# The last output transfer as two halves of 64 partitions, on SyncE and ScalarE

## What was changed

The last piece of the output (h = 1, j = 1, columns 256 to 511 of the row) goes out in two transfers. SyncE issues the one of partitions 0 to 63. ScalarE waits for the count of its own finishing steps, then issues the one of partitions 64 to 127. Both count up the same semaphore, and SyncE's last wait is for ten transfers in place of nine.

```diff
                 else:
                     sp.wait_ge(z_out_a, n - LAST_TWO + 1)
-                sp.dma_start(out_d[h, j, :, a:b], result[:, h, j, a:b]).then_inc(stored, 16)
-            sp.wait_ge(stored, 16 * len(FINALS))
+
+                p = P if n + 1 < len(FINALS) else P // 2
+                sp.dma_start(out_d[h, j, 0:p, a:b], result[0:p, h, j, a:b]).then_inc(stored, 16)
+            sp.wait_ge(stored, 16 * (len(FINALS) + 1))
...
                 nc.scalar.activation(result[:, h, j, a:b], ps[:, bank, a:b], ACT.Identity,
                                      bias=bias[:, j:j + 1]).then_inc(z_out_a, 1)
+            act.wait_ge(z_out_a, 2)
+            act.dma_start(out_d[h, j, P // 2:P, a:b], result[P // 2:P, h, j, a:b]).then_inc(stored, 16)
```

## What the kernel has to compute

```python
# layer 1 (cond): a language bias of 5 goes into the router's logits, no base bias
base = x @ W.T
logits = x @ Wr.T + one_hot(language) * 5.0
gates = sum over top 2 of one_hot(expert) * softmax(top-2 logits)
h = einsum('btd,erd->bter', x, A)
y = base + 2 * einsum('bter,bte,eor->bto', h, gates, B)
# layer 2 (ffn): the same on y, with b_base and its own router
base = y @ W_base.T + b_base
...
out = x + base + 2 * einsum('ter,te,eor->to', y_A, w, B)
```

## Where the time went without the edit

| what | us |
|---|---|
| time, median of three runs | 74.14 |
| time of the profiled execution | 73.65 |
| its span on the core | 71.9 |
| TensorE (PE) busy | 68.2 |
| VectorE (DVE) busy | 51.1 |
| ScalarE (ACT) busy | 32.8 |

### Profiler output for the unedited kernel

One profiled execution on the slowest core, in us unless ns is written; L12 is line 12 of the kernel. 1 busy time (PEld: TensorE's weight loads), 2 busy tenths in 40 slices (PEclk: granted clock), 3 DMA queues, 4 the chain that ended last, 5 costly groups with the idle time before them and its releaser, 6 DMA issues.

```text
span 71.9 us, 1122 instructions
## 1 busy us (share of the span) xinstructions
PE 68.2 (95%) x399; PEld 59.3 (83%) x399; DVE 51.1 (71%) x127; ACT 32.8 (46%) x59; POOL 10.9 (15%) x15
## 2 busy tenths in 40 slices
PE   5989999999999999999999999999999999999950
PEld 2268999999999999999888878977888888888940
DVE  0070779479999999999999864695979342089920
ACT  5254675589989992694545035030033170000050
POOL 4000000000000000000000029950000599200000
PEclk9999999999999999999999999999999999999999
DMA  0999999970000000000000000000000000009875
GB/s 8 301 267 392 399 400 425 433 302 23 0 0 0 0 5 0 0 0 9 0 0 0 0 0 0 0 5 0 0 0 0 0 9 0 0 0 374 324 290 180
DMA packets 3173, 7.45 MB, mean 104 GB/s; under 512 B 608, under 2 KB 992, under 8 KB 2912
## 3 DMA queue, kind: packets, MB, share of 16 engines
q1 hardware_dynamic: 3168, 7.38, 27.4%
HBM read 5.28 MB, written 2.10 MB: 103 GB/s over the span
## 4 chain that ended last, share of the span: by engine, by line
PE 91%; DMA 4%; ACT 1%; issue 0%
PE ps L507 25%; PE ps L509 24%; PE ps L508 24%; PE ps L625 5%; PE ps L629 4%; PE ps L628 4%; DMA s<-in_s 4%; PE ps L595 2%; PE ps L605 2%; ACT s_h L256 1%; PE ps L607 1%; ACT xt L316 1%
## 5 line engine op out<-in xcount | busy, mean ns | idle before, releaser
L196 POOL TENSOR_TENSOR xt<-xt,s 128x512 f32<-128x512 f32 x8 | 10.1, 1291 | 50.1 <-DVE gated L406 50.1
L331 DVE TENSOR_TENSOR s_l<-s,s_h 128x1024 fp32r<-128x1024 f32 (+5 forms) x11 | 10.0, 932 | 3.1 <-ACT s_h L256 3.0
L252 ACT COPY s<-ps 128x512 f32<-128x512 f32 x8 | 4.7, 587 | 15.0 <-PE ps L509 15.0
L507 PE MATMUL ps<-cw,xt_h 128*128 128x272 f32 x32 | 9.3, 289 | 0.0
L508 PE MATMUL ps<-cw,xt_h 128*128 128x272 f32 x32 | 9.2, 288 | 0.0
L509 PE MATMUL ps<-cw,xt_l 128*128 128x272 f32 x32 | 9.2, 287 | 0.0
L421 DVE SCALAR_TENSOR_TENSOR xt<-ps,bias,xt 128x512 f32<-128x512 f32 x7 | 5.0, 748 | 3.4 <-PE ps L509 3.4
L256 ACT CAST s_h<-s 128x256 fp32r<-128x256 f32 (+4 forms) x7 | 4.5, 668 | 4.0 <-DMA s<-in_s 3.9
L508 PEld LDWEIGHTS ps<-cw,xt_h 128*128 128x128 f32 x32 | 6.0, 189 | 0.0
L507 PEld LDWEIGHTS ps<-cw,xt_h 128*128 128x128 f32 x32 | 6.0, 188 | 0.0
L509 PEld LDWEIGHTS ps<-cw,xt_l 128*128 128x128 f32 x32 | 6.0, 188 | 0.0
(11 more groups left out here) (121 smaller groups left out, 170.6 us busy)
## 6 DMA issues: line engine op xcount, KB each, us to landing
xt<-in_xt SPq DMA_DIRECT2D x2, 1024.0 KB, 9.5
out<-xt SPq DMA_DIRECT2D x7, 256.0 KB, 2.0
s<-in_s SPq DMA_DIRECT2D x2, 516.0 KB, 6.0
m2b<-in_m2b SPq DMA_DIRECT2D x1, 512.0 KB, 7.2
s<-in_s SPq DMA_DIRECT2D x1, 324.0 KB, 4.7
m<-in_m SPq DMA_DIRECT2D x1, 272.0 KB, 7.4
s<-in_s SPq DMA_DIRECT2D x1, 260.0 KB, 2.7
s<-in_s SPq DMA_DIRECT2D x1, 256.0 KB, 2.8
```

The costliest lines, as they stand in the source:

```text
L196: nc.gpsimd.tensor_tensor(result[:, h, j, :], result[:, h, j, :], terms[:, n, :], ALU.add).then_inc(x_plus, 1)
L252: nc.scalar.copy(terms[:, n, :], ps[:, bank, :]).then_inc(term_out, 1)
L331: return nc.vector.tensor_tensor(out, whole, hi.bitcast(f32), ALU.subtract)
L507: nc.tensor.matmul(out, lhs[0], rhs[0], start=start, stop=False, skip_group_check=again)
```

## Measured

The edit cost 0.55% of the run time.

With the change the kernel takes 74.22 us as a median of 14 runs, against 73.85 us before in 14 runs. The ratio is 1.0055 with a 95% interval of 1.0029 to 1.0081: about 0.4 us slower.

What follows compares the result with a forecast made beforehand. It took the end to be bounded by an issue, bytes behind the two pieces before, and a fixed rest. Only the issue shortens: 74.14 - 0.1 = 74.04 us, predicted as 74.05 us, range 73.5 to 74.5 us.

Steps and rivals of the forecast that it cites:

- What bounds the end: Last two microseconds, no engine computing: an issue of 0.33 us, bytes at about 350 GB/s, a fixed rest of about 0.4 us.
- The issue gets shorter (minus 0.1 us): SyncE's last issue: 64 partitions may cost less than the 0.33 us of 128; at most 0.16 us gained, 0.1 us counted.
- The bytes follow at once and take 0.38 us on one queue or two: Last 128 KB, behind the two pieces before: 0.38 us at 348 GB/s from one queue or two, all engines being busy.
- ScalarE's half runs beside SyncE's and adds nothing: Output's last piece: ScalarE's half starts after the same step, runs beside SyncE's, adds nothing if its issue costs the same.
- The way to the other side that it named: ScalarE's issue, first on an unused queue, starts or lands late: 0.8 us more gives 74.9 us; slower by over 1%: 0.09.

## Review

### Why the prediction was wrong

The change made the kernel slower by 0.4 us (ratio 1.0055, 1.0029 to 1.0081) because a transfer of 64 partitions is slower to issue and later to start than one of 128, and because the second half's bytes came behind the first's instead of beside them; nothing in the split pays that back. The number that shows it: with the last piece cut by columns, so that SyncE and ScalarE issued half of the bytes each at the same moment but from all 128 partitions, the tail from ScalarE's last step to the end was 2.23 us and the ratio 1.000 (0.996 to 1.004). Cut by partitions the tail was 2.68 us, and before the change 2.18 us. The measured 74.22 us lies near the predicted 74.05 us only because the effect is small and the forecast set out from three runs with a median of 74.14 us, where 14 runs gave 73.85 us; forecast was a gain of 0.1 us.

**What bounds the end: right.** The prediction put the end into an issue, bytes behind the bytes of the pieces before, and a fixed rest. No engine computes there, and the rest stayed at about 0.8 us from the last byte to the end.

**The issue gets shorter (minus 0.1 us): wrong, and this is the step that gave the sign.** The prediction took it that an issue of 64 partitions costs at most the 0.33 us of one of 128, and it drew on issues that it took to differ in the length of their rows. In fact its two extremes, 0.33 and 0.41 us, were both issues of 128 x 256, the last and the second to last of the output. Every issue it compared had 128 partitions, so no row bore on the point. Measured, the two halves took 0.53 and 0.55 us. It is not that they were issued at the same moment: the lower half stored alone, with nothing else issued, took 0.53 us, while two issues of 128 partitions at the same moment took 0.33 and 0.37 us. Nor is it the bytes: these two also moved 64 KB each.

**The bytes follow at once and take 0.38 us on one queue or two: wrong.** With the change the engines stood empty for 0.2 us first, and the 128 KB then took about 0.7 us at about 190 GB/s. The lone lower half also had its first byte only 1.2 us after the start of its issue, and took over 0.4 us for its 64 KB. With 128 partitions the bytes come sooner: the whole last piece on ScalarE's queue, where they can be told from the others, had its first byte 0.89 us after the start of the issue, while the pieces before it were still moving. A first byte after 1.2 us comes when those are through. That is how the longer issue turns into idle transfer engines.

**ScalarE's half runs beside SyncE's and adds nothing: wrong for halves of 64 partitions.** The two issues were alike, but ScalarE's first byte came 0.28 us behind SyncE's, when 54 of SyncE's 80 packets (a packet is a row of the transfer, or one of 16 small ones) had begun. With the upper half left out the tail was 2.35 us in place of 2.68 us. So of the 0.5 us by which the tail grew, the lone half accounts for 0.2 us and the second half for 0.3 us. This split comes from one profiled execution of each kernel; the timed ratios, 1.0055 both times, don't show it. With halves of all 128 partitions ScalarE's bytes came late as well, 1.03 us after the start of the issue, but the engines were full until then. What holds the second half's bytes back no run shows.

**The way to the other side that it named: right in the direction, wrong in the cause.** It was a late first use of ScalarE's queue, priced at 0.8 us. ScalarE's half did land late, 2.2 us after the start of its issue, but not for the first use: the whole last piece issued by ScalarE took 0.37 us to issue, with a tail of 2.26 us, 0.1 us more than before, and a ratio of 1.0019 (0.9979 to 1.0059). And with ScalarE left out, both halves issued by SyncE in a row, the kernel was slower still: 1.0095 (1.006 to 1.0129), two issues in 1.15 us and a tail of 2.99 us.

**Which 64 partitions: a small part.** With even partitions on one engine and odd ones on the other the ratio stayed at 1.006 (1.0013 to 1.0108), with a tail of 2.58 us. The Trainium skill, "SBUF — State Buffer", section "Door 1: The DMA port swizzle", says that partitions 0 to 63 reach only 8 of the 16 ports that transfers use; its section "Can I just issue two DMAs to hit both halves?" adds that two transfers at once, one from each half, were only 6% better than one. The trace agrees with the first: partitions 0 to 63 alone took 55 ns a packet and 0.45 us for their 64 KB, partitions 32 to 95 alone 39 ns and 0.33 us. For the second it shows more than 6%, but far from double: the two halves of the change moved at about 190 GB/s together, against 146 GB/s for the lower half alone. But the lone transfer's issue and first byte were as late in either place, and the even and odd halves had a tail only 0.1 us shorter than the lower and upper ones, so the place accounts for about 0.1 us of the 0.5 us.

**The chance that two issuing engines help.** The Trainium skill, "DMA: Bandwidth & Descriptors", section "Issuing engines are not separate DMA queues", says that issuing from several engines saves only the sequencer's time for the issue. The runs agree: the two halves issued side by side had a tail of 2.68 us and issued in a row one of 2.99 us, and the cut by columns, also side by side, gained nothing over one transfer (ratio 1.000). With one transfer there is no second issue ahead of it to save.

Why a transfer of 64 partitions takes 0.2 us longer to issue than one of 128 stays open. Neither its bytes, nor its place, nor its queue, nor a second issue beside it explains it, and numbers of partitions other than 64 and 128 were not run. The number is not all that sets an issue's length: the loads at the start of the kernel, all of 128 partitions, took 0.38 to 0.78 us.

### What to carry to other kernels

Leave a transfer at 128 partitions; if it has to be split, cut it along the row. Two transfers issued at the same moment need not move at the same moment: look when each queue's first packet begins. Before pricing a smaller transfer, look whether the trace has an issue of that number of partitions at all, and call the price unknown if it has none. Here the transfer engines were full nearly to the end, so splitting the last transfer could not speed up its bytes, and the delay of its first byte beyond what the bytes ahead of it covered came out as time.

### What was not expected of the hardware

- An issue of 64 partitions took 0.53 to 0.59 us on either queue, and one of 128 partitions 0.33 to 0.41 us among the output's, with rows of 512 bytes to 2 KB.
- The first byte of 64 partitions alone came 1.2 us after the start of the issue, that of 128 partitions on ScalarE's queue 0.89 us.
- Two issues of 128 partitions at the same moment from SyncE and ScalarE took 0.33 and 0.37 us, the same as each has when issued alone, but ScalarE's first byte came after 1.03 us, in place of 0.89 us alone. With 64 partitions each it came 0.28 us behind SyncE's.
- A packet of partitions 0 to 63 took 55 ns in the mean and one of partitions 32 to 95 took 39 ns (16 small packets of the 80 counted in), and the 64 KB 0.45 and 0.33 us.
